# A graph network's first transposes moved into its counting stage, and its scatter done over ranges of 128 nodes

## The diff under test

`SHIFT` goes from 6 to 7, so a range of the scatter has 128 nodes in place of 64. In the last group of the counting, TensorE transposes one tile of `h` behind each of the first four quads, always into bank 6; ScalarE copies it twice, to `CT` as it is and to `hT_hi` rounded. VectorE makes the low halves behind the counting, from `CT`, by chunks of features in place of tiles of nodes. In the first of the twelve projections all products with `hT_hi` are done first, those with `hT0_lo` afterwards, each waiting for its chunk.

```diff
-    SHIFT = 6
+    SHIFT = 7
     WIN = 1 << SHIFT
...
@@ scalar @@
+            def quad(i, t=None):
+                high_parts(i, 0)
+                take_pair(i - 1, 1)
+                high_parts(i, 1)
+                if t is not None:
+                    eng.wait_ge(s["hT_ready"], t + 1)
+                    turned = bank[6].rearrange("p (c n) -> p c n", n=P)
+                    eng.activation(CT[:, :, t * P:(t + 1) * P], turned, ACT.Copy)
+                    eng.activation(hT_hi[:, :, t * P:(t + 1) * P], turned, ACT.Copy).then_inc(s["hT_taken"], 1)
+                take_pair(i, 0)
...
-                    quads(a, a + 2)
-                    take_group((a == 11) * 1, sums_ab[:, 2 * (a == 11):2 * (a == 11) + 2, :])
-                    quads(a + 2, b)
+                    quads(a, a + 1)
+                    if a == 5:
+                        quads(a + 1, a + 2)
+                        take_group(0, sums_ab[:, 0:2, :])
+                    else:
+                        quad(a + 1, 0)
+                        take_group(1, sums_ab[:, 2:4, :])
+                        for t in range(1, NT):
+                            quad(a + 1 + t, t)
+                    quads(a + 2 if a == 5 else a + 1 + NT, b)
...
-            for t in range(NT):
-                take_hT(0, t, bank[6:8], hT_hi)
...
@@ tensor @@
+                if g == len(GROUPS) - 1:
+                    count_quad(a)
+                    eng.wait_ge(s["idx_taken"], 4)
+                    for t in range(NT):
+                        eng.wait_ge(s["h_ready"], t + 1)
+                        need(eng, s["hT_taken"], t)
+                        transposes(h, t, bank[6]).then_inc(s["hT_ready"], 1)
+                        count_quad(a + 1 + t)
+                    a += 1 + NT
+                with eng.Fori(max(a, 1), b) as i:
+                    count_quad(i)
...
-            eng.wait_ge(s["idx_taken"], 4)
             eng.wait_ge(s["ea_evac"], 2 * QUADS)
-            for t in range(NT):
-                if t >= 2:
-                    eng.wait_ge(s["hT_low"], t - 1)
-                transpose_h(0, t, bank[6:8])
+            eng.wait_ge(s["hT_taken"], NT)
...
-                for c in range(NT):
+                if n == 0:
+                    for c in range(NT):
+                        for w in (qkv_hi[j], qkv_lo[j]):
+                            eng.matmul(bank[6], w[:, c, at], hT_hi[:, c, :], start=(c == 0 and w is qkv_hi[j]), stop=False)
+                    for c in range(NT):
+                        eng.wait_ge(s["hT_low"], c + 1)
+                        mm = eng.matmul(bank[6], qkv_hi[j][:, c, at], hT0_lo[:, c, :], start=False, stop=(c == NT - 1))
+                for c in range(NT) if n else ():
...
-            eng.wait_ge(s["hT_low"], NT)
             for n in range(NT + 2):
                 project_in(n)
...
@@ vector @@
-            def low_hT(t):
-
-                at = slice(t * P, (t + 1) * P)
-                eng.wait_ge(s["hT_taken"], t + 1)
-                eng.tensor_tensor(hT0_lo[:, :, at], bank[6 + t % 2].rearrange("p (c n) -> p c n", n=P),
-                                  hT_hi[:, :, at].bitcast(f32), ALU.subtract).then_inc(s["hT_low"], 1)
-
-            for t in range(NT):
-                low_hT(t)
+            eng.wait_ge(s["hT_taken"], NT)
+            eng.wait_ge(s["counted"], T)
+            for c in range(NT):
+                eng.tensor_tensor(hT0_lo[:, c, :], CT[:, c, :], hT_hi[:, c, :].bitcast(f32), ALU.subtract
+                                  ).then_inc(s["hT_low"], 1)
```

More of the change, by code:

```diff
@@ L548, in take_group @@
                     eng.activation(to[:, t, :], bank[2 * (g % 2) + t][:, :], ACT.Copy).then_inc(s["ct_taken"], 1)
+            def quad(i, t=None):
[8 more added lines that the diff above has]
+                take_pair(i, 0)
             def quads(a, b):
                 with eng.Fori(a, b) as i:
[L552 to L555, removed]
+                    quad(i)
             for (a, b), loaded in zip(EA_PARTS[1:], (s["ea_in1"], s["ea_in2"], s["ea_in3"])):
@@ L801, in _, with count_quad @@
                         clear(bank[2 * (g % 2) + t][:, :])
-                with eng.Fori(max(a, 1), b) as i:
+                def count_quad(i):
                     for q in range(4):
```

## The computation

```python
edge_index = jnp.stack([src, dst])              # dst is sorted
h = jnp.maximum(_layernorm(x, axis=-1), 0.0)
x = x + _L0_gnn_ref(h, edge_index, ...)
...
# first layer
q = (x @ Wq + bq).reshape(N, H, HEAD)
k = (x @ Wk + bk).reshape(N, H, HEAD)
v = (x @ Wv + bv).reshape(N, H, HEAD)
scores = jnp.einsum('nhd,mhd->nhm', q, k) / np.sqrt(HEAD)
adj = jnp.zeros((N, N), jnp.float32).at[edge_index[0], edge_index[1]].set(1.0)
...
# second layer
edge_feat = jnp.concatenate([x[src], x[dst], edge_attr], axis=-1)
h = mish(edge_feat @ W1 + b1)
messages = mish(h @ W2 + b2)
agg = jax.ops.segment_sum(messages, dst, num_segments=x.shape[0])
...
```

## The kernel as it stood

| what | before |
| --- | --- |
| time, median of 3 runs (lowest to highest) | 802.57 us (797.75 to 804.09) |
| the profiled execution, its time / its span | 800.37 us / 798.8 us |
| busy share of TensorE's matmuls, VectorE, ScalarE, GpSimd | 93%, 77%, 54%, 36% |
| chain that ended last: TensorE, VectorE, ScalarE | 74%, 17%, 4% |
| scatter (L1034): matmul instructions, busy | 600, 74.6 us |
| edge loop, 330 to 630 us: TensorE, VectorE busy of 300.00 us | 299.87, 275.44 us |
| 8 fp32 matmul instructions of 256 columns (L886), in the chain | 1.73 us |

### Its profile

How to read it: one execution, slowest core, us unless ns; L and a number is a source line. 1 busy time by engine, 2 the same in 40 slices (tenths; PEclk the granted TensorE clock), 3 DMA queues, 4 the chain that set the end, 5 groups by cost and what they waited for, 6 DMA issues and landing times.

```text
span 798.8 us, 13098 instructions
## 1 busy us (share of the span) xinstructions
PE 742.2 (93%) x3681; PEld 558.6 (70%) x3682; DVE 617.5 (77%) x1121; ACT 430.1 (54%) x845; POOL 290.7 (36%) x297
## 2 busy tenths in 40 slices
PE   6898888989899997999999999999999989789995
PEld 5666676564357435888888888888888844548774
DVE  7989777998646517999998999999999726664677
ACT  3444211351543106788888888888887615554340
POOL 2411301001220067766656665666660002154120
PEclk9999999999999999999999999999999989769998
DMA  9621404104000368777755555656560202000001
GB/s 237 217 95 66 141 1 162 49 2 145 27 0 1 132 163 214 188 182 175 171 123 120 118 121 116 130 110 127 117 130 11 80 1 60 1 0 1 1 0 53
DMA packets 42156, 75.65 MB, mean 95 GB/s; under 512 B 12771, under 2 KB 17275, under 8 KB 41742
## 3 DMA queue, kind: packets, MB, share of 16 engines
q0 software_dynamic: 18448, 46.33, 26.2%
q1 hardware_dynamic: 23678, 28.93, 11.6%
HBM read 67.65 MB, written 7.60 MB: 94 GB/s over the span
## 4 chain that ended last, share of the span: by engine, by line
PE 74%; DVE 17%; ACT 4%; issue 3%; DMA 1%; POOL 0%; DVEq 0%; ACTq 0%; SPq 0%; POOLq 0%
PE banks L758 9%; PE banks L1034 8%; PE banks L1023 8%; PE banks L1022 8%; PE banks L1021 8%; PE banks L999 4%; PE banks L764 4%; PE banks L766 3%; PE banks L765 3%; PE banks L787 2%; PE banks L1040 2%; PE banks L1016 2%; PE banks L1005 2%; PE banks L1004 2%; DVE bn_st L1227 2%
## 5 line engine op out<-in xcount | busy, mean ns | idle before, releaser
L428 POOL DMA_INDIRECT WA<-dst_table,idx_now x68 | 112.8, 1659 | 20.7 <-issue 20.7
L1023 PE MATMUL banks<-w_hi,h_lo 128*128 128x512 f32 x272 | 108.0, 397 | 0.0
L1022 PE MATMUL banks<-w_lo,h_hi 128*128 128x512 f32 x272 | 107.8, 396 | 0.0
L1021 PE MATMUL banks<-w_hi,h_hi 128*128 128x512 f32 x272 | 107.6, 396 | 0.0
L419 POOL DMA_INDIRECT WA<-src_table,idx_now x68 | 73.7, 1084 | 36.7 <-POOL idx_now L415 26.3
L1034 PEld LDWEIGHTS banks<-oh,mB 128*128 128x128 f32 x600 | 77.7, 192 | 8.1 <-issue 2.3
L1034 PE MATMUL banks<-oh,mB 128*128 x600 | 74.6, 269 | 1.7 <-issue 1.7
L1508 DVE SCALAR_TENSOR_TENSOR mB<-uB,banks 128x512 f32<-128x512 f32 x68 | 46.7, 687 | 21.9 <-ACT uB L652 20.8
L1023 PEld LDWEIGHTS banks<-w_hi,h_lo 128*128 128x128 f32 x272 | 51.6, 190 | 11.9
L1022 PEld LDWEIGHTS banks<-w_lo,h_hi 128*128 128x128 f32 x272 | 51.5, 189 | 12.0
L787 PE MATMUL banks<-oh_cnt,oh_src 128*128 128x512 f32 x136 | 50.1, 451 | 8.9 <-DVE oh_cnt L1258 8.8
(11 more groups left out here) (283 smaller groups left out, 1798.3 us busy)
## 6 DMA issues: line engine op xcount, KB each, us to landing
WA<-in_L_gnn_W SPq DMA_DIRECT2D x6, 1024.0 KB, 6.4
eaT<-eaT_dram SPq DMA_DIRECT2D x34, 128.0 KB, 2.6
WA<-in_L_gnn_W POOLq DMA_DIRECT2D x4, 1024.0 KB, 10.2
eaT_dram<-eaT_out SPq DMA_DIRECT2D x3, 1280.0 KB, 4.4
WA<-in_L_gnn_Ws SPq DMA_DIRECT2D x3, 1024.0 KB, 5.5
WA<-in_edge_attr SPq DMA_DIRECT2D x2, 768.0 KB, 10.2
WA<-src_table,idx_now POOLq DMA_INDIRECT x68, 3.6
WA<-dst_table,idx_now POOLq DMA_INDIRECT x68, 4.9
```

The source lines that it names most:

```text
L428: eng.indirect_dma_start(out=G[:, 2 * k + j, :], out_offset=None, in_=dst_table, in_offset=bass.IndirectOffsetOnAxis(ap=idx_now[:, k, 2 + ...
L1021: eng.matmul(to, hi, w2_hi[:, c, :], start=False, stop=False)
L1022: eng.matmul(to, hi, w2_lo[:, c, :], start=False, stop=False)
L1023: mm = eng.matmul(to, lo, w2_hi[:, c, :], start=False, stop=(c == NT - 1))
```

## Timing with the edit

Run time went down by 0.72%.

The changed kernel takes 793.12 us (median of 13 runs, 789.79 to 797.48), the kernel before in the same comparison 798.36 us (13 runs, 797.40 to 804.34). The ratio is 0.9928, 95% interval 0.9911 to 0.9945: 4.4 to 7.1 us faster (5.2 us between the medians, 5.7 by the ratio). The profiled execution took 791.64 us, its span is 790.1 us.

A forecast was written before the change was run, and what follows sets the result against it. Bound by the round trip ahead of the projections and by TensorE in the edge loop: 3.1 us net there plus 3.5 from the ranges, less about 1 for slips, is 5.6, from 802.57 to 797 us, range 790.5 to 802.5.

The forecast's parts named there:

- What bounds the stage: Behind the counting: the projections and VectorE's work are bound by the chain before the first projection and move with it.
- The transposes inside the counting: Last group of counts: four transpose groups of about 0.55 us and ScalarE's double copies end it about 1.5 us later.
- The round trip: Between counting and first projection: transposing, rounding and subtracting no longer delay it; its end comes 4.6 us sooner.
- The ranges: Scatter in the edge loop: 71 ranges instead of 75, at about equal cost per instruction, save 3.5 us.
- The other side: Scatter: unhidden load, 64 more columns cost 54 ns in 568 instructions, 31 us, about 830 us; over 1% slower: 0.07.

## Review

### Why the prediction was right, and which of its terms were not

The prediction was 797 us from 802.57, 5.6 us faster; measured were 5.2 us by the medians of one comparison (798.36 to 793.12 us) and 5.7 by the ratio, 0.9928 (interval 0.9911 to 0.9945). The 802.57 us that it starts from was a median of 3 runs, 4.2 us above that of 13. **The main cause is the work behind the counting: with the early transposes and the reordered first projection alone, and ranges of 64 nodes as before, the ratio was 0.9946 (0.9926 to 0.9966); with ranges of 128 nodes alone it was 0.9995 (0.9979 to 1.0012).** From the end of the counting to the first attention scores the trace shows 28.48 us where it was 31.98.

Point by point:

- *What bounds the stage: right.* The prediction said that the projections and VectorE's work behind them hang on the round trip between three engines ahead of the first projection, and move with it. The second projection started 3.6 us sooner behind the counting, and the first scores 3.5 us sooner: hardly any of it was lost in between.
- *The transposes inside the counting: their cost was put too high.* The prediction gave them 1.5 us. The last group of counts took 25.85 us with them and 25.84 without. TensorE was busy 1.8 us longer in it, and all of that went into its idle time, because there VectorE set the pace, busy all through the stretch of 15 us in which three of the four groups of transposes stand.
- *The round trip: its gain was put too high by 1.0 us.* The prediction expected 4.6 us, with a low half at 0.65 to 0.9 us. A low half took 1.04 us, because GpSimd copied the value weights out of SBUF at the same time; with those copies held back the four took 2.50 us in place of 4.17. Holding them back gains little, though: the first scores came only 0.2 us sooner, since the copies then slow VectorE's next subtractions. The Trainium skill, "GPSIMD Engine Reference", Key points, says that GpSimd shares its SBUF interfaces with VectorE and that there is contention with instructions that have two SBUF inputs. The trace agrees: the low halves now read both inputs from SBUF, and they took 1.04 us with the copies beside them and 0.62 without.
- *The ranges: this term was wrong.* The prediction had four ranges of 0.87 us less, 3.5 us, kept about 1 us back for slips, and held that an instruction of 128 columns costs about what one of 64 does, since the weight load and not the columns sets the pace. The ranges did fall from 75 to 71, which gives 3.6 us (a second range in a tile costs 0.89 us). But in each of 68 tiles the first range rose from 0.84 to 0.89 us, which takes back 3.4. The step that failed is the equal price for every instruction. It held for all but the first of a tile, which follow each other in 112 ns with 64 and with 128 columns (and with 32). The first instruction's weight load is done beside the product ahead of it, so its columns set its time: 60 ns with 64, 108 with 128, and 48 ns in each of 68 tiles are 3.3 us. The average over two ranges, 108 ns, from which the prediction worked, hides this.
- *The other side*, 128 columns at 54 ns more an instruction, did not come: 112 ns were measured, as with 64, and 48 ns more only for the first instruction of a tile. At 256 columns the scatter did become dear, 1.73 us a range, and the kernel took 841.78 us, where the kernel before took 801.44 beside it.

So the total was right partly because errors cancel: the counting was 1.5 us better, the round trip 1.0 us worse, the ranges gave 0.2 us and not 2.5. By the stages that is 3.7 us, less than the interval's 4.4 to 7.1. A candidate for the rest is the clock. With the old wait ahead of the first projection TensorE's clock fell to half there in one of three traces of the old round trip, at a price of 2.3 us in that execution, and it fell also in the run that kept the early transposes but took the old order back, where TensorE idled 3.66 us first; in four traces with the new order it did not fall. How often it falls the runs don't say, so this share stays open. A second candidate stands at the end of the edge loop, where the two profiled executions differ by 3.4 us: there the clock was at half for 7 us in the kernel before and at full in the changed one. It fell there in all three traces with ranges of 32 or 64 nodes and in one of five with 128 or 256, so the wider ranges may have a hand in it; with them alone the kernel gained 1.7 us at most, and no run separates this from chance.

The Trainium skill, "TensorE: Matmul & The Clock Gate", What's actually happening, says that the throttled clock is the default and that activity releases it. The traces agree as far as they go: the falls ahead of the first projection came right behind 0.98 us of idle TensorE in the one trace and during the 3.66 us in the other. But the gap of 0.98 us also stands in the two traces of the old round trip without a fall, so it alone doesn't decide.

### What to carry to other kernels

Work put into the idle time of an engine that another engine paces can be free: here four groups of transposes lengthened their stage by 0.01 us. Read the pacing engine's busy share of that stretch first. Where an operand has two parts and one is late, begin with the products that need only the early part: by an estimate that was worth 2.5 of 3.6 us here. When a change makes fewer but larger pieces, price the first instruction of a run apart from those behind it: where its weight load is already done, its columns count in full. Multiply such a small slip by its number before booking the saving.

### What the runs showed of the hardware

In a row of fp32 matmul instructions that each load 128 columns of weights, the starts stood 112 ns apart with 32, 64 and 128 moving columns and 216 with 256: up to 128 columns fewer of them save nothing. The first of a row, whose load was done beside the product ahead of it, took 28, 60, 108 and 220 ns. The Trainium skill, "TensorE: Matmul & The Clock Gate", LDWEIGHTS, gives a weight load as its columns over 1.2 ns, which is an estimate of 107 ns here. The measured 112 ns is near it; with the first instruction's shorter time this speaks for the load as what sets the pace, though no run changed the load itself.

GpSimd and VectorE slowed each other when both worked in SBUF: VectorE's subtraction from 0.62 to 1.04 us, GpSimd's copy of 512 columns from 0.57 us (four in 2.29, in the kernel before) to 0.92 (four in 3.67).
